# Loading the first attention job's queries and keys in two halves of 1024 tokens

## The diff under test

The load of the first job is cut at token 1024. The queries and keys of the first half are issued after the stores of segment 2 have been issued and those of segments 0 and 1 have landed, ahead of the input of segment 5 and the stores of segment 3. The second half, with the values of all 2048 tokens, is issued where the whole load was. TensorE waits for the first half before the first unit, and for the rest before the first unit of row block 8. Each half has twelve transfers of queries and keys, so that there are twelve more in all; a row of one is 2 KB long, and not 4 KB. The other jobs keep their one load.

```diff
+    first_late = [i for i, *_ in m_units].index(SBLK // 2)
...
-        filled = s.sem("filled")
+        filled, half_in = s.sem("filled"), s.sem("half_in")
...
-                def load(j, u):
+                def load(j, u, cells=slice(0, SEQ), done=None, with_v=True):
...
-                        sp.dma_start(qa[u][r * HD:(r + 1) * HD],
-                                     qk_parts[qp, bass.ds(g_ * GS * HD, GS * HD), bass.ds(tok, SEQ)]
-                                     .rearrange("(m d) n -> d m n", d=HD)).then_inc(loaded[u], 16)
...
+                        sp.dma_start(qa[u][r * HD:(r + 1) * HD, :, cells],
+                                     qk_parts[qp, bass.ds(g_ * GS * HD, GS * HD), tok + cells.start:tok + cells.stop]
+                                     .rearrange("(m d) n -> d m n", d=HD)).then_inc(done or loaded[u], 16)
+                        sp.dma_start(ka[u][r * HD:(r + 1) * HD, cells],
+                                     qk_parts[kp, bass.ds(D + g_ * HD, HD), tok + cells.start:tok + cells.stop]
+                                     ).then_inc(done or loaded[u], 16)
+                    if not with_v:
+                        return
...
                 for n in range(AHEAD):
                     load_x(n + 2)
                     store_parts(n)
+                    if n == AHEAD // 2:
+                        for u in range(2):
+                            sp.wait_ge(part_stored[u], 64 * (AHEAD // 4))
+                        load(0, 0, slice(0, SEQ // 2), half_in, False)
                 for u in range(2):
                     sp.wait_ge(part_stored[u], 64 * (AHEAD // 2))
-                load(0, 0)
+                load(0, 0, slice(SEQ // 2, SEQ))
...
                 def run(jm, je, um, ue):
-                    if jm is not None:
+                    if jm is not None and je is not None:
                         pe.wait_ge(loaded[um], ...)
...
                         if kind == "max":
+                            if je is None and n == first_late:
+                                pe.wait_ge(loaded[um], LOADS)
                             max_unit(jm, um, n)
...
                 pe.wait_ge(v_copied, AHEAD)
+                pe.wait_ge(half_in, 16 * 2 * len(QK_PAIRS))
                 groups(pe.Fori, run)
```

More of the change, by code:

```diff
@@ L198, in load @@
                     for r, (qp, kp) in enumerate(QK_PAIRS):
-                        sp.dma_start(qa[u][r * HD:(r + 1) * HD],
-                                     qk_parts[qp, bass.ds(g_ * GS * HD, GS * HD), bass.ds(tok, SEQ)]
-                                     .rearrange("(m d) n -> d m n", d=HD)).then_inc(loaded[u], 16)
-                        sp.dma_start(ka[u][r * HD:(r + 1) * HD],
-                                     qk_parts[kp, bass.ds(D + g_ * HD, HD), bass.ds(tok, SEQ)]
-                                     ).then_inc(loaded[u], 16)
+                        sp.dma_start(qa[u][r * HD:(r + 1) * HD, :, cells],
[6 more added lines that the diff above has]
+                        return
                     sp.dma_start(va[u][:, :, 0:HD],
```

## What the kernel has to compute

```python
q = (x @ wq.T).reshape(b, s, NKV, GS, HD)     # NKV = 4 groups, GS = 4 heads, HD = 16
k = (x @ wk.T).reshape(b, s, NKV, HD)
v = (x @ wv.T).reshape(b, s, NKV, HD)
att = jnp.einsum('bsgmd,btgd->bgmst', q, k) / scale
att = jnp.where(causal, -jnp.inf, att)
att = jax.nn.softmax(att, axis=-1)
ctx = jnp.einsum('bgmst,btgd->bsgmd', att, v).reshape(b, s, DIM)
return ctx @ wo.T
```

## Baseline

| | |
|---|---|
| median time of 3 runs | 2859.34 us (2857.41 to 2860.69) |
| profiled execution: its time, its span | 2864.46 us, 2862.7 us |
| busy share of the span: TensorE, VectorE, ScalarE, GpSimd | 77%, 67%, 52%, 39% |
| mean granted TensorE clock | 0.859 of full speed |

### Its profile

How to read it: one execution, slowest core, us unless ns; L and a number is a source line. 1 busy time by engine, 2 the same in 40 slices (tenths; PEclk the granted TensorE clock), 3 DMA queues, 4 the chain that set the end, 5 groups by cost and what they waited for, 6 DMA issues and landing times. The chain is left out here.

```text
span 2862.7 us, 35563 instructions
## 1 busy us (share of the span) xinstructions
PE 2202.1 (77%) x10298; PEld 977.4 (34%) x10299; DVE 1932.3 (67%) x2231; ACT 1500.8 (52%) x2619; POOL 1108.7 (39%) x971
## 2 busy tenths in 40 slices
PE   4679999999999985349999345577777878777676
PEld 2323333333333214336666121123232323232334
DVE  2678778687787603412222478999989898989981
ACT  2116766666666782012222247576766666676441
POOL 1101111101111110120000348989788888878640
PEclk7859999999999997679999667678787879797778
DMA  7840033032130005721110672424261525243410
GB/s 155 145 195 9 15 40 42 12 42 38 15 41 15 13 14 187 251 71 31 32 33 29 206 219 59 110 60 126 44 155 44 141 53 132 72 112 82 104 35 15
DMA packets 178368, 228.63 MB, mean 80 GB/s; under 512 B 51991, under 2 KB 110583, under 8 KB 177924
## 3 DMA queue, kind: packets, MB, share of 16 engines
q1 hardware_dynamic: 167306, 200.68, 29.7%
q10 hardware_dynamic: 7826, 17.61, 1.7%
q0 software_dynamic: 3072, 8.39, 0.9%
HBM read 162.53 MB, written 63.95 MB: 79 GB/s over the span
## 5 line engine op out<-in xcount | busy, mean ns | idle before, releaser
L513 DVE TENSOR_REDUCE att_mx<-att_mx_ps 128x1 f32<-128x1024 f32 (+5 forms) x704 | 661.4, 977 | 246.3 <-PE att_mx_ps L304 166.0
L440 ACT ACTIVATE att_prob<-att_st_ps 128x512 f32<-128x512 f32 (+3 forms) x1280 | 600.5, 537 | 319.5 <-PE att_st_ps L334 309.6
L2016 POOL TENSOR_TENSOR ssm_h<-ssm_du_s,ssm_b_sb 128x512 f32<-128x512 f32 x512 | 637.0, 1273 | 187.4 <-DVE ssm_hc L1902 136.0
L1846 DVE TENSOR_TENSOR_SCAN ssm_h<-ssm_decay,ssm_carry,ssm_h 128x512 f32<-128x512 f32 x448 | 549.7, 1270 | 52.6 <-POOL ssm_h L2016 36.5
L1717 ACT ACTIVATE ssm_decay<-ssm_delta_s,ssm_a_neg 128x512 f32<-128x512 f32 x512 | 350.7, 687 | 307.5 <-DVE ssm_h L1846 303.0
L317 PE MATMUL att_mx_ps<-att_ka,att_qa 96*128 96x512 bf16 (+3 forms) x1280 | 371.5, 365 | 80.2 <-DVE att_mx L513 48.6
L334 PE MATMUL att_st_ps<-att_qa,att_ka 99*128 99x512 bf16 (+3 forms) x1280 | 380.6, 353 | 32.9 <-ACT att_prob L440 19.5
L347 PE MATMUL att_acc_ps<-att_prob,att_va 128*32 128x512 f32 (+3 forms) x2560 | 300.8, 542 | 4.1 <-POOL att_prob L466 4.0
L1902 DVE TENSOR_TENSOR ssm_hc<-ssm_h,ssm_c_ps 128x2048 f32<-128x2048 f32 x128 | 290.0, 2265 | 2.1 <-PE ssm_y_ps L1594 1.2
L466 POOL TENSOR_SCALAR_AFFINE_SELECT att_prob<-att_prob 128x512 f32<-128x512 f32 x128 | 81.3, 635 | 480.2 <-ACT att_prob L440 480.2
L334 PEld LDWEIGHTS att_st_ps<-att_qa,att_ka 99*128 99x128 bf16 x1280 | 108.6, 97 | 345.2 <-ACT att_prob L440 242.8
(11 more groups left out here) (224 smaller groups left out, 2696.4 us busy)
## 6 DMA issues: line engine op xcount, KB each, us to landing
ssm_delta_s<-delta_rows SPq DMA_DIRECT2D x128, 256.0 KB, 4.5
ssm_du_s<-du_rows SPq DMA_DIRECT2D x128, 256.0 KB, 6.6
att_qa<-qk_parts SPq DMA_DIRECT2D x48, 256.0 KB, 10.0
moe_w<-in_ew ACTq DMA_DIRECT2D x1, 8192.0 KB, 23.3
moe_w<-in_ew SPq DMA_DIRECT2D x1, 8192.0 KB, 41.8
ssm_b_sb<-b_rows SPq DMA_DIRECT2D x128, 64.0 KB, 3.5
delta_rows<-ssm_delta SPq DMA_DIRECT2D x8, 1024.0 KB, 4.4
du_rows<-ssm_du SPq DMA_DIRECT2D x32, 256.0 KB, 5.0
```

Source lines behind the costliest of these rows:

```text
L440: act.activation(prob[:, e % PRING, c0:SEG], st_ps[:, e % 3, c0:SEG], ACT.Exp, scale=HD ** -0.5).then_inc(exp_done, 1)
L513: dve.tensor_reduce(mx[:, heads[0]:heads[-1] + 1, i, int(t0 > 0)], src, AX.X, ALU.max).then_inc(mx_read, 1)
L1846: dve.tensor_tensor_scan(h[:, k % RING], decay[:, k % DRING], h[:, k % RING], 0.0 if first else carry[:, k:k + 1], ALU.mult, ALU.add).then ...
L2016: pool.tensor_tensor(h[:, k % RING], du_s[:, c % 2, j], b_sb[:, g], ALU.mult).then_inc(drive_done, 1)
```

## Forecast, written ahead of the run

The prediction took TensorE's 30.23 us idle gap before the first job's load landed to lie wholly on the path setting the end; 18 us earlier start less 1 us gave 17 us off 2859.3, so 2842 us, range 2836 to 2852 us.

## Measured

New time over old: 0.995, so faster.

| | before | after |
|---|---|---|
| median of 19 runs each | 2862.01 us (2855.74 to 2874.27) | 2848.46 us (2841.48 to 2857.66) |
| profiled execution: its time, its span | 2864.46 us, 2862.7 us | 2857.66 us, 2855.9 us |
| first unit of TensorE | 66.9 us | 48.2 us |
| last reduction of the first job's maxima | 191.3 us | 173.3 us |

The ratio is 0.995, with a 95% interval of 0.9937 to 0.9962: on 2862.0 us that is 14.3 us off (10.9 to 18.0); the two medians differ by 13.5 us. The change is faster, by half a per cent. The profiled execution after is the slowest of its 19, so its stages show where time went in that execution, and not how much of it in the median.

What follows compares the result with a forecast made beforehand.

Steps and rivals of the forecast that it cites:

- The start: TensorE's idle gap before the first job: first half estimated at 9.7 us plus some 2 us, first unit near 49 us, 18 us earlier.
- The second half: Rest of the first job's load: may start near 53 us, land near 66 us, needed near 87 us, so no new wait.
- The price in the queue: Twelve more issues at 0.46 us push segment 3's stores some 1.5 us later in issue and behind the half's data.
- The wait for segment 7's input: Wait of 12 us in the first job, said to follow from the first units and so to shift unchanged.
- The rival: In-order queue dates everything before 125 us; segment 3 and second half 6 us later, gain given back, 2865 us; no separate chance.
- Short rows: Rows of 2 KB in the cut load may cost a microsecond, taken off the 18 us gain.
- 17 us to the end: Whole kernel: 18 us from the earlier start less 1 us, taken off 2859.3 us to give 2842 us.

## Looking back

### Why the prediction was right, and what it left out

The main cause of the gain is that TensorE starts on the first job 18.7 us earlier, at 48.2 us and not at 66.9 us, out of an idle gap in which it had nothing else to do. With the same transfers in the same order, but TensorE made to wait for the whole load, the first unit began at 64.3 us and the kernel was 0.13% slower than before (interval 0.01 to 0.25%): the start, and not the new order, makes the gain.

- **The start.** The prediction put the first unit near 49 us, from the rate at which the old load moved (2.1 MB in 20.8 us). It came at 48.2 us: the first half took 10.7 us from its first issue, 37.4 us. About half of the move is the cut and half the early issue: with the cut alone, both halves issued at the old place, the first unit began at 57.3 us. The old load was slow: in most slices of the window in which it ran between 94 and 140 GB/s were moved, and each of its transfers of queries and keys lands in 16 partitions. The Trainium skill's page "SBUF — State Buffer" (section "Door 1: The DMA port swizzle") says that bandwidth depends on how many of 16 ports the partitions reach, and gives 104 GB/s measured and about 109 GB/s as the limit for 16 partitions. The load's mean of 101 GB/s is of that size, though single slices went above the limit; no run here varied the partitions, so that they are the reason is not shown.
- **The second half.** It was to land near 66 us, before the unit that needs it near 87 us. It had landed by 64.3 us, when the kernel that waits for it began, and in the changed kernel TensorE ran the unit that needs it at 85.3 us, straight behind the unit before. So no new wait. That the first part must be large enough for this shows with the cut at token 512: TensorE began at 38.6 us, but the ninth unit waited 13.6 us for the rest, and the first job's maxima ended at 179.0 us instead of 173.3 us. The price in the queue was a little higher than thought: the last store of segment 3 went out 2.8 us later (43.3 to 46.1 us) and not 1.5 us, and no wait of TensorE came of it.
- **The wait for segment 7's input.** It was to shift unchanged, and did: 11.6 us long against 12.0 us, 18.5 us earlier. The rival, that the in-order queue dates everything up to there and takes the gain back (2865 us), is refuted by this.
- **Short rows.** They were charged 1 us. The transfers of half the size took 4.3 us to land instead of 9.2 us; no run shows the 1 us.
- **The step that was missing.** The prediction took 17 us to the end, as if every later stage only shifted. The first job's maxima did end 18.0 us earlier, but the time gained 14.3 us (10.9 to 18.0). With the twelve transfers SyncE's program is 13 instructions longer, and that alone, as fulfilled waits in the kernel before, with no transfer moved, made the kernel 0.22% slower (0.12 to 0.32%), 6.3 us. Most of it was seen in the loop of the experts' stage: 312.9 us before, 317.4 us after the change, 318.6 us with the longer SyncE program alone, by gaps in TensorE's issue of 6.9 to 7.0 us in all in place of 1.9 us. In front of these gaps stands a load that SyncE issues at the end of each turn: its step from the last store to that load takes 1.1 us and not 0.9 us, and TensorE's weight loads waited 11.9 us in all for these loads after the change, and 7.2 us before. All six kernels with a SyncE program longer by 12 or 13 instructions had the slower step and that stage at 316 to 319 us; both without had 0.9 us and 312 to 313 us. TensorE's own extra instruction is not to blame: with it alone the stage took 312.2 us and the kernel the time of before (1.0002, 0.9987 to 1.0016).

So 18.0 us gained less about 6.3 us makes 11.7 us, inside the measured interval. The interval just reaches 18.0 us as well, so the changed kernel's own time does not prove the loss; the old kernel with the longer SyncE program does. That the forecast of 2842 us still held the measured 2848.5 us within its range (2836 to 2852 us) is in part luck: the range was not drawn for this loss, which no term of the prediction names. The old time it was taken from, 2859.3 us from three runs, was also 2.7 us below the median of 19.

Why SyncE needs 0.2 us more at the end of each turn, a thousand microseconds behind the added instructions, stays open: it wasn't tried which number of instructions costs how much, nor whether it is their number or where the loop then lies in the program. Over 17 turns it makes 3.6 us, an estimate, of the 4.5 us by which the experts' stage was longer; that the later load delays TensorE is read from the rows, and no run changed that load alone. In the one profile of the changed kernel the stretch from the first job's maxima to the experts' stage was also 4.1 us longer than before; the kernel with the cut at 512 showed the same and four others with the longer program did not, so that this is not explained by it.

### What to carry to other kernels

Where an engine idles for one large load that it reads in order, cut the load and start on the part that is needed first; the gain is the earlier start as long as the work on the first part outlasts the rest of the load (24 units did, 8 did not). Date each wait behind the cut with rows before trusting the whole gain. And when a stage gains what was planned and the whole kernel does not, compare the length of the later stages, which the change does not touch: a few instructions more on one engine (13 here) can cost a later loop some microseconds, and adding as many idle ones to the old kernel shows it. Where a gap has no named cause, look at what the other engines, the one that issues the transfers too, did just before it.

### What was not expected of the hardware

Thirteen instructions of fulfilled waits on SyncE, passed while it had nothing to do, cost 6.3 us (3.4 to 9.2 us) of a kernel of 2864 us. In the experts' loop SyncE itself is slower at the end of each turn: 1.11 us from a store to the next load, and 0.90 us in the kernel before. On TensorE this shows as gaps of at most 0.6 us, 17 of them, 7.0 us together, where the kernel before had 10 gaps of at most 0.2 us, 1.9 us together. One more instruction on TensorE itself left SyncE's step at 0.90 us and 0.6 us of such gaps.
